# Attention: first and last steps written out, and the value blocks turned by DMA

## The diff under test

- The steps are run by `run`: the first pair of heads and the last are written out, the six between them stay a loop. Steps 0 and 1 have no sums over zeros, and the last head's steps no work for a head after it. The clearing of tiles and the semaphores' offsets go.
- Value blocks: ScalarE and VectorE split the projected block by feature, with its bias, into two fp16 tiles, and two DMA transposes per block put them into place. They are issued behind tile 0 of the step. Blocks 0 and 1 are made within step 0.
- The adding of the output bias moves behind step 0. The weights of the first head are loaded between the blocks of x.
- The last two steps' sums go to two banks, and their outputs to three.

```diff
+        last_sums, last_outputs = front[0][:, 0:TB], [front[1][:, 0:TB], front[1][:, TB:HALF]]
...
+        def since(engine, what, count):
+            if not (isinstance(count, int) and count <= 0):
+                engine.wait_ge(what, count)
+        def run(engine, step):
+            for m in range(SPP):
+                step(m, 0, m, True, False)
+            with engine.Fori(1, PAIRS - 1) as pair:
+                for m in range(SPP):
+                    step(pair * SPP + m, pair, m, False, False)
+            for m in range(SPP):
+                step((PAIRS - 1) * SPP + m, PAIRS - 1, m, False, m >= NB)
+        def blocks_made(n):
+            return 1 if isinstance(n, int) and n == 0 else n + 3
...
+            load_x(0)
+            load_x(1)
             load_qkv(0)
+            load_x(2)
+            load_x(3)
+            sp.dma_start(S.ident[:, :], ident_in).then_inc(ident_loaded, 16)
...
+            def turn_values(i, b, count):
+                tiles = slice(b * TPB, (b + 1) * TPB)
+                sp.wait_ge(v_hi, count)
+                sp.dma_start_transpose(Vh[i][:, tiles, :], vfh[:, :]).then_inc(v_turned, 16)
+                sp.wait_ge(v_lo, count)
+                sp.dma_start_transpose(Vl[i][:, tiles, :], vfl[:, :]).then_inc(v_turned, 16)
...
+                    if t == 0 and n < STEPS - 2:
+                        turn_values(*value_block(m), blocks_made(n))
+                    if n == 0 and t >= 2:
+                        turn_values(0, t - 2, t)
...
-            for z in (WOh[1], WOl[1]):
-                pool.memset(fp(z[:, :]), 0.0)
-            pool.memset(rowsum[1][:, :, :], 1.0)
-            for z in (Vh[1], Vl[1], Th[0]):
-                ins = pool.memset(z[:, :, :].bitcast(FP32), 0.0)
-            ins.then_inc(zeros_ready, 1)
-            pool.memset(Tl[0][:, :, :].bitcast(FP32), 0.0)
...
-            def turn_values(bank=mbank):
-                for i in range(TPB):
-                    mm = pe.transpose(bank[:, i * P:(i + 1) * P], vft[:, i * P:(i + 1) * P], S.ident[:, :])
-                mm.then_inc(v_turned, 1)
...
-            for b in range(2):
-                if b:
-                    pe.wait_ge(v_stored, b)
-                project(V, 0, b, v_made)
-                pe.wait_ge(v_stored, b + 1)
-                if b:
-                    pe.wait_ge(v_lo, b)
-                turn_values(obank)
             project(Q, 0, 0, q_made)
-            pe.wait_ge(v_lo, 2)
-            pe.wait_ge(zeros_ready, 1)
-            values(0, 1, 0)
...
-                    pe.wait_ge(k_lo, n + NB)
-                project(V, iv, bv, v_made)
-                values(1, h2, q2)
+                if makes_values:
+                    if b and not last:
+                        pe.wait_ge(k_lo, n + NB)
+                    project(V, iv, bv, v_made)
+                if has_rest:
+                    pe.wait_ge(v_turned, 32 * NH * NB if last and b >= 2 else n * 32 + 64)
+                    values(1, h2, q2)
                 score(n, 1, 0, hh, qq)
                 score(n, 1, 1, hh, qq)
-                pe.wait_ge(v_stored, n + 3)
-                turn_values()
-                last_values(n, h2, q2)
+                if first and m == 0:
+                    project(V, 0, 0, v_made, obank)
+                if has_rest:
+                    last_values(n, h2, q2)
...
-                hq, bq, _ = at(m + 1)
-                project(Q, hq, bq, q_made)
-                pe.wait_ge(ya_added, n + 2)
-                outputs(obank, 2, h2, yb_made)
+                if makes_values:
+                    pe.wait_ge(v_lo, blocks_made(n))
+                if makes_query:
+                    hq, bq, _ = at(m + 1)
+                    project(Q, hq, bq, q_made)
+                if has_rest:
+                    pe.wait_ge(ya_added, n - 1)
+                    outputs(obank, 2, h2, yb_made)
...
+                if not last:
+                    if b == 0:
+                        pe.wait_ge(w_split, pair * 2 + (hh + 2))
+                    pe.wait_ge(q_lo, n + 2)
+                    project(K, 1 - hh, b, k_made)
+                if first and m == 0:
+                    pe.wait_ge(v_lo, 2)
+                    project(V, 0, 1, v_made, obank)
+                if first and m == 1:
+                    pe.wait_ge(v_lo, 3)
+                if has_first:
+                    first_values(n, h1, q1, n * 32 + 32 if b == 1 else None)
...
+            values(1, h0, q0)
+            last_values(STEPS, h0, q0)
+            pe.wait_ge(exps_ready, STEPS * 2 * TPB)
+            for t in range(TPB):
+                pe.wait_ge(turned_hi[t], STEPS * 16)
+            values(0, h1, q1, last_sums)
+            values(1, h1, q1, last_sums)
+            pe.wait_ge(o_lo, STEPS - 1)
+            outputs(obank, 0, h0, ya_made)
+            for t in range(TPB):
+                pe.wait_ge(turned_lo[t], STEPS * 16)
+            values(2, h1, q1, last_sums)
+            pe.wait_ge(ya_added, STEPS - 1)
+            outputs(obank, 2, h0, yb_made)
+            pe.wait_ge(o_lo, STEPS)
+            outputs(last_outputs[0], 0, h1, ya_made)
+            outputs(last_outputs[1], 2, h1, yb_made)
...
-            def store_values(i, count):
+            def values_hi(i, count, bank=mbank):
                 act.wait_ge(v_made, count)
-                act.activation(vft[:, :], mbank[:, :], ACT.Identity, bias=bias[i][:, V:V + 1]).then_inc(v_stored, 1)
-            def values_hi(i, b, count, bank=mbank):
-                act.wait_ge(v_turned, count)
-                act.activation(Vh[i][:, b * TPB:(b + 1) * TPB, :].rearrange("p t d -> p (t d)"), bank[:, :],
-                               ACT.Copy).then_inc(v_hi, 1)
+                since(act, v_turned, count * 32 - 32)
+                act.activation(vfh[:, :], bank[:, :], ACT.Identity, bias=bias[i][:, V:V + 1]).then_inc(v_hi, 1)
...
+            out_hi(STEPS - 1)
+            act.wait_ge(yb_made, STEPS - 1)
+            out_hi(STEPS, last_sums)
...
-            for b in range(2):
-                values_lo(0, b, b + 1, obank)
             queries_lo(0, 0, 1)
-            dve.memset(rinv[:, :], 1.0).then_inc(rinv_ready, 1)
-            dve.wait_ge(bo_raw, 16)
-            for t in range(NT):
-                ins = dve.tensor_tensor(S.x[:, t, :], S.x[:, t, :], bo_sb[:, :], ALU.add)
-            ins.then_inc(ya_added, 1)
-            dve.wait_ge(ya_added, 1)
-            dve.sem_inc(yb_added, 1)
...
+                if has_first:
+                    invert_sums(at(m - 1)[2], n)
+                if first and m == 0:
+                    add_bias()
+                    dve.wait_ge(residual_ready, 1)
```

More of the change, by code:

```diff
@@ L264, in attention_stage @@
         bo_sb = sb("bo", [P, DM], FP32)
-        nothing = sb("nothing", [P, TPB + 2], FP32)
         halfmax = sb("halfmax", [P, TPB, 2], FP32)
@@ L303, in attention_stage @@
         SPP = 2 * NB
-        EXPS0, HI0, LO0 = 2, 1, 2
-        THI0, TLO0 = 16, 32
+        STEPS, LAST = NH * NB, (NH - 1) * NB
+        PAIRS = NH // 2
         def at(m):
@@ L323, in _, with load_x @@
         def _(sp):
-            for b in range(NB):
+            def load_x(b):
                 sp.dma_start(S.x[:, b * TPB:(b + 1) * TPB, :],
                              x_in[b * TB:(b + 1) * TB, :].rearrange("(t p) d -> p t d", p=P)).then_inc(x_loaded[b], 16)
-            sp.dma_start(S.ident[:, :], ident_in).then_inc(ident_loaded, 16)
             def load_qkv(h):
@@ L356, in step @@
                     else:
-                        sp.wait_ge(e_lo_dve, n * 2 + (t - 1 + LO0))
+                        sp.wait_ge(e_lo_dve, n * 2 + (t - 1))
                     turn(Tl, El, qq, t).then_inc(turned_lo[t], 16)
[L359 to L369, removed]
+                    if t == 0 and n < STEPS - 2:
+                        turn_values(*value_block(m), blocks_made(n))
+                    if n == 0 and t >= 2:
+                        turn_values(0, t - 2, t)
+                    h = pair * 2 + hh
+                    if b == 0 and t == 1 and h + 1 < NH:
+                        sp.wait_ge(wo_split, h + 1)
+                        load_o(h + 1)
+                    if b == 0 and t == 2 and h + 2 < NH:
+                        sp.wait_ge(w_split, h + 2)
+                        load_qkv(h + 2)
+            for n in range(STEPS):
                 step(n, n // SPP, n % SPP)
@@ L392, in exps_lo @@
             def exps_lo(n, t):
-                pool.wait_ge(e_hi, n * TPB + (t + 1 + HI0))
-                pool.wait_ge(turned_lo[t + 2], n * 16 + TLO0)
+                pool.wait_ge(e_hi, n * TPB + (t + 1))
+                since(pool, turned_lo[t + 2], n * 16)
                 pool.tensor_tensor(El[t][:, 0:HALF], E[t][:, 0:HALF], Eh[t][:, 0:HALF], ALU.subtract)
@@ L399, in _, with step @@
             split_qkv(0, 0)
-            for z in (WOh[1], WOl[1]):
-                pool.memset(fp(z[:, :]), 0.0)
-            pool.memset(rowsum[1][:, :, :], 1.0)
-            for z in (Vh[1], Vl[1], Th[0]):
```

(222 more changed lines are left out.)

21 lines of the change are left out of this document (7 added, 14 removed).

## What the kernel has to compute

```python
q = _mxfp4_matmul(x, wq_codes, wq_scales) + bq
k = _mxfp4_matmul(x, wk_codes, wk_scales) + bk
v = _mxfp4_matmul(x, wv_codes, wv_scales) + bv
...
scores = jnp.einsum('bqhd,bkhd->bhqk', q, k) / jnp.sqrt(jnp.float32(HEAD_DIM))
attn = jax.nn.softmax(scores, axis=-1)
out = jnp.einsum('bhqk,bkhd->bqhd', attn, v).reshape(B, S, NUM_HEADS * HEAD_DIM)
return _mxfp4_matmul(out, wo_codes, wo_scales) + bo
```

## The kernel as it stood

| what | value |
|---|---|
| median of 3 runs | 3057.54 us (3057.54 to 3057.95) |
| the profiled execution, and its span | 3058.51 us, 3056.4 us |
| TensorE, VectorE, ScalarE, GpSimd busy in the span | 92%, 71%, 53%, 43% |
| DMA transposes of exponentials | 2 x 256, about 4.8 and 4.5 us from issue to landing |
| TensorE transposes of a value block: x256, first and last start in the loop | 67.7 and 1854.3 us |
| pitch of the 512-column fp16 matmuls, of the 256-column output matmuls | 0.215 us, 0.12 us |
| first value matmul after the last step's first piece | 1871.8 us |
| last output matmul | 1902.0 us |

### Profiler output for the unedited kernel

The page is one execution under the profiler, slowest core; times in us unless marked ns, Lnnn a source line. Parts: engine busy times, 40 slices in busy tenths (PEclk is TensorE's granted clock), DMA queues, the critical chain, the costliest instruction groups (busy, mean ns, idle before and its releaser), DMA issues. The chain is left out here.

```text
span 3056.4 us, 40806 instructions
## 1 busy us (share of the span) xinstructions
PE 2807.1 (92%) x14538; PEld 1853.8 (61%) x14538; DVE 2177.6 (71%) x2764; ACT 1622.7 (53%) x2221; POOL 1308.9 (43%) x920
## 2 busy tenths in 40 slices
PE   5999999999999999999999997999997954899999
PEld 3555555555555555555555554788886854788888
DVE  7666776676666676667667665995666798896565
ACT  3676667666667667667667664432223210432222
POOL 4334334334324423433433432385554445266554
PEclk9999999999999999999999999999998977999999
DMA  2988898898898898888889886152331001153322
GB/s 63 171 159 148 163 165 147 157 172 148 155 171 148 154 170 150 156 163 157 156 158 164 153 158 117 42 142 71 86 92 63 1 14 42 35 130 76 94 75 79
DMA packets 1099902, 371.87 MB, mean 122 GB/s; under 512 B 1069776, under 2 KB 1081552, under 8 KB 1093712
## 3 DMA queue, kind: packets, MB, share of 16 engines
q1 hardware_dynamic: 1099728, 369.54, 62.1%
HBM read 96.31 MB, written 4.72 MB: 33 GB/s over the span
## 5 line engine op out<-in xcount | busy, mean ns | idle before, releaser
L396 POOL TENSOR_TENSOR a_exponentials_lo<-a_exponentials,a_exponentials_hi 128x1024 f16<-128x1024 f32 x128 | 273.1, 2134 | 1143.3 <-ACT a_exponentials_hi L617 1143.3
L617 ACT ACTIVATE a_exponentials_hi<-a_exponentials 128x2048 f16<-128x2048 f32 x256 | 488.8, 1909 | 9.0
L686 DVE TENSOR_REDUCE a_halfmax<-a_scores_front 128x1 f32<-128x1024 f32 x256 | 312.9, 1222 | 204.9 <-PE a_scores_front L461 204.5
L469 PE MATMUL a_out<-a_turned_hi,a_values_hi 128*128 128x512 f16 x1056 | 403.1, 382 | 1.0 <-DVE residual L736 1.0
L469 PE MATMUL a_out<-a_turned_hi,a_values_lo 128*128 128x512 f16 x1056 | 401.7, 380 | 0.0
L686 DVE TENSOR_REDUCE a_halfmax<-a_scores_back 128x1 f32<-128x1024 f32 x256 | 313.6, 1225 | 102.1 <-PE a_scores_back L461 93.2
L607 ACT ACTIVATE a_exponentials<-a_scores_front,a_negmax 128x1024 f32<-128x1024 f32 x256 | 284.3, 1111 | 169.7 <-DVE a_negmax L691 169.6
L1014 POOL TENSOR_TENSOR mr_e_inner_lo<-mr_e_inner,mr_e_inner_hi 128x512 fp32r<-128x512 f32 x160 | 219.4, 1371 | 236.4 <-ACT mr_e_inner_hi L1244 236.4
L1074 PE MATMUL mr_banks<-normed_hi,mr_e_w_hi 128*128 128x512 f32 x768 | 302.1, 393 | 1.4 <-ACT mr_weights_by_expert L1233 1.4
L1074 PE MATMUL mr_banks<-normed_lo,mr_e_w_hi 128*128 128x512 f32 x768 | 300.7, 392 | 0.0
L1074 PE MATMUL mr_banks<-normed_hi,mr_e_w_lo 128*128 128x512 f32 x768 | 298.9, 389 | 0.0
(11 more groups left out here) (283 smaller groups left out, 6379.7 us busy)
## 6 DMA issues: line engine op xcount, KB each, us to landing
mr_weights_by_feature<-weights_by_expert SPq DMA_DIRECT2D x30, 768.0 KB, 7.0
mr_e_raw<-in_experts_w SPq DMA_DIRECT2D x48, 384.0 KB, 3.3
mr_weights_by_feature<-weights_by_expert SPq DMA_DIRECT2D x28, 512.0 KB, 7.3
mr_weights_by_feature<-weights_by_expert SPq DMA_DIRECT2D x38, 256.0 KB, 5.2
a_codes<-in_wqkv_codes SPq DMA_DIRECT2D x18, 385.5 KB, 4.4
a_scales<-in_wqkv_scales SPq DMA_DIRECT2D x18, 384.0 KB, 4.4
a_turned_hi<-a_exponentials_hi SPq DMA_TRANSPOSE x256, 4.8
a_turned_lo<-a_exponentials_lo SPq DMA_TRANSPOSE x256, 4.5
```

Of the source, the lines that this page charges most:

```text
L396: pool.tensor_tensor(El[t][:, 0:HALF], E[t][:, 0:HALF], Eh[t][:, 0:HALF], ALU.subtract)
L469: mm = pe.matmul(obank[:, :], (Vh if v == "h" else Vl)[hv][:, kt, :], (Th if e == "hi" else Tl)[qv][:, kt, :], start=(i == 0), stop=(i == ...
L617: act.activation(Eh[t % 2][:, :], E[t % 2][:, :], ACT.Copy).then_inc(e_hi, 1)
L686: dve.tensor_reduce(halfmax[:, t, half:half + 1], half_of(t, half), AX.X, ALU.max).then_inc(half_ready, 1)
```

## Timing with the edit

New time over old: 0.990, so faster.

The changed kernel takes 3028.1 us (3023.95 to 3028.8, 4 runs) against 3057.73 us before: a ratio of 0.990, interval 0.9883 to 0.9917. It is 29.6 us faster. The profiled execution took 3028.8 us, and its span is 3026.7 us.

The account below looks back on a forecast made before the run. Attention had TensorE 96% and DMA 87% busy; steady steps were taken as held by ScalarE's exponentials ahead of out_hi. Savings of 5, 10, 11, 9 and 8 us, 43 together, took 3057.5 to about 3015 us, 8 in 10 between 2997 and 3032.

Parts of the forecast that it names:

- The four transposes of a step: Attention's 64 steps: dropping four TensorE transposes, 0.44 us, moves out_hi by 0.08 us at most; over 62 steps 5 us.
- The first maximum would come 10 us earlier: Start of attention: query, its parts and scores need about 4.5 us from 46.99, so about 51.5 instead of 61.41.
- Steps 0 and 1 would take 23 us each: First two steps: without matmuls on zeros, scores, maximum and exponentials hold each at about 23 us, saving 11 us.
- The last head and the tail: End of attention: dropped projections, value blocks and query save 9 us; a tail of 22 us saves 8 us.
- Two small transposes: DMA queue, each step: two quarter-size transposes cost 2 x 0.8 us and fit into 3.7 us free.
- The strongest rival: DMA queue: small transposes take a large one's 3.1 us, DMA needs 30.9 us a step, about 3170 us; slower: 0.06.

## Looking back

### Why the prediction was right in direction and 13 us too low

The main cause of the gain of 29.6 us is the start: without GpSimd's clearing of tiles, and with two value blocks, 14 matmuls on zeros and 16 bias adds no longer ahead of it, the first row maximum of the attention comes at 34.8 in place of 61.4 us. With the clearing put back alone it came at 51.1, and the kernel took 3043.3 us in place of 3028.1. The end of this attention, from step 60 of its 64, adds 15.9 us; its parts were not run one by one, but the stretch took 125.6 to 126.2 us in all five traces with written-out ends, and 141.9 us before. Against them stands a loss of 13.1 us in steps 0 and 1, made by the one pair of tiles through which the value blocks go to DMA: with a second pair alone these steps fell from 67.0 to 53.2 us, and the kernel took 3013.6 us. With TensorE turning the values again and all else as in the change it took 3021.8 us, so that the transposes by DMA, as they were done, took some 6 us from the gain: 9.8 us in steps 0 and 1, less 4.0 us in steps 2 to 59.

The steps of the prediction, one by one:

- The four transposes of a step, 0.44 us, would nearly all become wait, since out_hi stands behind the exponentials of tile 1; 0.08 us a step would stay. The mechanism held, and the size was off: 0.18 us stayed (a steady step fell from 28.31 to 28.13 us in the mean). The trace before showed out_hi 0.08 us behind the end of the exponentials' last piece, and the forecast took that end as the limit; after, out_hi starts 0.10 us behind that piece's start, while the piece is 0.20 us long. Of the 10 us that 0.18 makes over 58 steps, only 2.3 us arrived. The cost of the loop's return grew: the two steps around it take 58.5 us after, five times, and 57.0 before, seven times. The forecast had no term for that.
- The first maximum would come 10 us earlier. It came 26.6 us earlier. The count began where TensorE is done with the keys (46.99 us) and took what lies ahead of that as given; from there on it was right, 4.6 us for a forecast 4.5. What failed is that the removed clearing on GpSimd had no term at all. It held VectorE: the four normalizing operations beside it took 8.97 us before and 1.38 us without it, and TensorE came to the keys 15.0 us earlier (the new order of the loads has a part in that: with the old order alone put back the first maximum came 2.7 us later).
- Steps 0 and 1 would take 23 us each, and save 11. They took 67.0 us against 53.9, 13.1 us more. This is the step that cost the forecast most, and it failed twice. The forecast let scores, maximum and exponentials alone set the pace of these steps. The four value blocks made there, two of them moved in from ahead of step 0, had no term, and neither had the pair of tiles that they share: ScalarE waited for its transposes three times, 17.5 us in all. And the 16 bias adds were counted as gone, while they only moved from before step 0 to before step 1, 5.45 us of VectorE again right ahead of a maximum. Even with two pairs of tiles these steps took 53.2 us, not 46; with TensorE turning the values, 57.2.
- The last head and the tail would save 9 + 8 us. They saved 15.9 us.
- Two small transposes would fit into the DMA queue, 2 x 0.8 us. They fit, at a higher price: in the steady stretch DMA's share rose from 0.87 to 0.96, which over a step is 24.6 to 27.0 us, 1.2 us for each. In the steady steps no engine waited for them. The strongest rival, a small transpose as long as a large one, did not come: issuing a small one takes the queue 1.27 us in the median, issuing a large one 1.96 us. Its idea, that the DMA transposes hold a step, was true in the first two steps alone, by the time until a transpose had landed (DMA's share was 0.63 there).

The sum of the forecast was 43 us. The start gave 17 us more than forecast, steps 0 and 1 took 24 us more (13 lost for 11 gained), steps 2 to 59 gave 3 less, the end 1 less, and 2 us were lost behind this attention, where nothing changed and where four traces of the experiments lie between 1152.3 and 1155.4 us. 43 + 17 - 24 - 3 - 1 - 2 is 30. The two large errors had opposite signs and nearly met. That is luck: the direction was forecast for reasons that hold in part, and the nearness of the sum is not to the forecast's credit.

The Trainium skill, in "SBUF — State Buffer", section "Who interferes with whom", says that VectorE's tensor_scalar can run in a mode that takes the port pair it shares with GpSimd, and that whoever comes second is blocked fully. The trace agrees for which operations suffer: beside the clearings of the kernel before (0.9 to 3.7 us each), the four normalizing operations, which are tensor_scalar, take 2.2 us each in the mean for 0.35, and the small tensor_tensor operations beside the clearings keep their 0.17 us. By the same section the lock is held for one instruction; in the run with the clearing put back, VectorE stood for 16.67 us, over eight clearings in a row, the longest of which took 3.54 us, so that here the measured wait is longer than one instruction. Why, no run shows.

### What to carry to other kernels

Ask of work that is taken off one engine what ran beside it on another: here putting back the clearing on GpSimd moved the first maximum by 16.3 us, because it held VectorE. When a transpose on TensorE becomes one by DMA, its cost is the time until the tile in front of it is free again; in steady steps that was hidden, and at the start, where several blocks are made close together, having one pair of tiles in place of two cost 13.8 us. Work that is moved from before one step to before the next has not left the path.

### What the runs showed of the hardware

- A clearing on GpSimd beside a VectorE tensor_scalar: 128x8 took 16.67 us while eight clearings ran in a row, against 0.17 us where GpSimd did nothing beside it.
- In the medians of the steady stretch, a DMA transpose of 128x512 fp16 landed 2.5 and 2.8 us after its issue (low and high parts), one of 128x2048 after 5.0 and 4.7 us: a quarter of the data, over half of the latency. The share of the DMA engines that it takes, 1.2 us, is also above a quarter of the large one's 3.1 us.
- At the loop's return VectorE stood 5.3 us on average with no release to wait for, five times, in the kernel with written-out ends and DMA transposes. In the kernel before it stood 0.7 to 0.9 us, seven times; with written-out ends and transposes on TensorE, 3.2 to 3.5 us, five times. In both kernels with written-out ends the scores that it reads next had ended well before, 3.2 to 4.1 us ahead of the maximum with the DMA transposes and 2.1 to 2.2 us without.
